# Turning the attention probabilities by DMA instead of TensorE in two attentions of a four-layer kernel

## The diff under test

The eight (`wide(0)`) or four (`wide(1)`) transposes of PE in a step are replaced by two transposing DMAs issued from SP, which work on f16 halves that are made ahead of the turn.

- ACT makes the high halves from the exponentials by a copy with the reciprocal as its scale, one for each of four heads (`probs_hi`); DVE makes the low halves from the same in one operation for each head (`probs_lo`). `normalise`, `pT_hi`, `pT_lo` and `probs_T` are gone; the reciprocal stays (`inverse`).
- SP waits for the high halves and issues their turn, then waits for the low halves and issues theirs (`turn_probs`). The halves have one buffer (the tile `hid`, seen as f16). The result has one buffer in `wide(0)` and two that alternate in `wide(1)`. Weight loads of a step stand behind the step's turns in SP's queue (`wide_loads`); before they stood alone.
- Keys and values are projected two units ahead instead of one, into two alternating banks (KV and PT0); one more of them stands in each prologue.
- In `wide(1)` `attend` of unit s−1 moves to the end of PE's step s, and `out_proj`, `out_hi`, `out_lo` and `add` one step later (`LATE`); it has one more step.
- The orders of the queues change with it. ACT in `wide(0)`: `soft`, `out_hi`, `probs_hi`, `kT_hi`, `keys`, `queries`, `roots`. DVE in `wide(0)`: `maxima`, `add`, `inverse`, `out_lo`, `probs_lo`, `kT_lo`, means, `queries`, `refine` with `keys`, weight piece. `sum_q` stands one step later for PE; the weight pieces of `wide(1)` one step earlier for ACT, and for DVE in the middle of a step.

The core of the diff:

```diff
+            def turn_probs(n, s):
+
+                U = n * UNITS + s
+                runs = HPG * TILES[n]
+                if U:
+                    sp.wait_ge(w_attn, U if n == 0 else max(U - 1, UNITS))
+                at = p_turned_slot(s, TILES[n])
+                sp.wait_ge(w_phi, U + 1)
+                sp.dma_start_transpose(pT_flat[:, at:at + runs * S].rearrange("p (r t) -> p r t", r=runs),
+                                       p16[:, 0:runs * S]).then_inc(w_turned_hi, 16)
+                at += runs * S
+                sp.wait_ge(w_plo, U + 1)
+                sp.dma_start_transpose(pT_flat[:, at:at + runs * S].rearrange("p (r t) -> p r t", r=runs),
+                                       p16[:, runs * S:2 * runs * S]).then_inc(w_turned, 16)
...
+            for n in range(2):
+                for s in range(UNITS):
+                    turn_probs(n, s)
+                    for k in wide_loads(n, s):
+                        load_item(k)
...
                 def attend(U, s):
-                    pe.wait_ge(w_plo, U)
-                    if s + 4 < UNITS:
-                        pe.wait_ge(w_meanq, U + 5)
+                    pe.wait_ge(w_turned_hi, 16 * U)
+                    pe.wait_ge(w_turned, 16 * U)
...
-                def probs_T(U, s):
-                    pe.wait_ge(w_pnorm, U + 1)
-                    if s >= 1:
-                        pe.wait_ge(w_plo, U)
-                    pv = probs[:, s % 2, 0:HPG * width].rearrange("p (h j t) -> p h j t", h=HPG, j=tiles)
-                    for j in range(tiles):
-                        for h in range(HPG):
-                            mm = pe.transpose(bank[PT0 + j][:, h * S:(h + 1) * S], pv[:, h, j, :], ident)
-                    mm.then_inc(w_probsT, 1)
...
+                    def probs_hi():
+
+                        if s < UNITS:
+                            act.wait_ge(w_inv, U + 1)
+                            if U:
+                                act.wait_ge(w_turned_hi, 16 * U)
+                            for h in range(HPG):
+                                pr = probs[:, par, h * width:(h + 1) * width].rearrange("p (j t) -> p j t", j=tiles)
+                                op = act.activation(p_part(0, h, tiles), pr, ACT.Copy, scale=inv_total[:, par, h:h + 1])
+                            op.then_inc(w_phi, 1)
...
+                    def probs_lo():
+
+                        if s < UNITS:
+                            dve.wait_ge(w_phi, U + 1)
+                            if U:
+                                dve.wait_ge(w_turned, 16 * U)
+                            for h in range(HPG):
+                                pr = probs[:, par, h * width:(h + 1) * width].rearrange("p (j t) -> p j t", j=tiles)
+                                op = dve.scalar_tensor_tensor(p_part(1, h, tiles), pr, inv_total[:, par, h:h + 1],
+                                                              p_part(0, h, tiles), ALU.mult, ALU.subtract)
+                            op.then_inc(w_plo, 1)
...
                 def project_kv(U, s):
-                    b, sl = (s + 1) % B, (par_a + (s + 1) // B) % 2
+                    b, sl = (s + 2) % B, (par_a + (s + 2) // B) % 2
...
+                    if s < UNITS - 4 and tiles == 1:
+                        sum_q(U - 1, s - 1)
+                    if s >= 1 and not LATE[n]:
                         attend(U, s)
...
+                    if s >= 1 + LATE[n]:
+                        out_proj(U - LATE[n], s - LATE[n], 0)
+                        out_proj(U - LATE[n], s - LATE[n], 1)
...
+                    if LATE[n] and 1 <= s <= UNITS:
+                        attend(U, s)
```

More of the change, by code:

```diff
@@ L171, in wide_pieces, with loads_in, wide_loads @@
     return []
+TILES, LATE = (2, 1), (0, 1)
+def loads_in(n):
+    loads = {}
+    for s in range(-1, UNITS + 1):
+        for k, p in wide_pieces(n, s):
+            if p == PIECES - 1 and k + 2 < len(ITEMS):
+                loads[k + 2] = s + 1
+    return loads
+WIDE_LOADS = [loads_in(n) for n in range(2)]
+FIRST_LOAD = [min(t) for t in WIDE_LOADS]
+def wide_loads(n, s):
+    return [k for k in sorted(WIDE_LOADS[n]) if min(WIDE_LOADS[n][k], UNITS - 1) == s]
 DOWN_LATE = [(FP - 1) * B - 2, (FP - 1) * B - 1, FP * B - 4, FP * B - 3, FP * B - 2, FP * B - 1]
@@ L1046, in wide @@
                 sum_q(U - 2, -2)
-                for s in range(UNITS + 1):
+                for s in range(UNITS + 1 + LATE[n]):
                     step(s)
@@ L1419, in query_root, with keys_of @@
                     root(chain, 0, 4)
+                def keys_of(u):
+                    for j in range(tiles):
+                        act.activation(squares[:, (4 + j) * P:(5 + j) * P], kv_bank(u)[:, 2 * j * P:(2 * j + 1) * P],
+                                       ACT.Square, accum_out=sumsq[:, j:j + 1])
+                    kv = kv_bank(u)[:, 0:tiles * 256].rearrange("p (j s) -> p j s", j=tiles)
+                    act.activation(v_hi[:, u % 4, 0:width].rearrange("p (j s) -> p j s", j=tiles), kv[:, :, P:2 * P],
+                                   ACT.Copy, scale=UNSCALE).then_inc(w_vhi, 1)
                 def prologue():
@@ L1510, in step, with keys_T @@
+                    def keys_T():
+                        if s < UNITS - 1:
+                            act.wait_ge(w_kT, U + 2)
+                            act.activation(kT_hi[:, 0:width], kv_bank(s + 1)[:, 0:width], ACT.Copy).then_inc(w_khi, 1)
                     if tiles == 2:
                         soft()
+                        out_hi()
+                        probs_hi()
+                        keys_T()
                         keys()
-                        out_hi()
+                        if s + 5 < UNITS:
+                            queries(s + 5)
```

269 lines of the change are left out of this document (142 added, 127 removed).

## The computation

```python
kv = concatenate([context, latents], axis=1)     # layer 1: 256 keys; layer 3: the context alone, 128 keys
q, k, v = heads(latents @ Wq), heads(kv @ Wk), heads(kv @ Wv)
q, k = rms_norm(q, q_norm_w), rms_norm(k, k_norm_w)
scores = einsum('bhgqd,bhkd->bhgqk', qg, k) * scale     # 4 query heads share a key head; layer 3 adds a mask
probs = softmax(scores)
out = einsum('bhgqk,bhkd->bhgqd', probs, v) @ Wo
```

## The kernel as it stood

| | us |
|---|---|
| median of three runs (2320.05 to 2321.43) | 2320.05 |
| the profiled execution | 2319.4 |
| its span | 2316.9 |
| PE busy in it | 2142.1 (92%) |
| DVE busy | 1707.7 (74%) |
| ACT busy | 1254.7 (54%) |
| POOL busy | 206.8 (9%) |

### One profiled run, no edit

One profiled execution on the slowest core, in us unless ns is written; L12 is line 12 of the kernel. 1 busy time (PEld: TensorE's weight loads), 2 busy tenths in 40 slices (PEclk: granted clock), 3 DMA queues, 4 the chain that ended last, 5 costly groups with the idle time before them and its releaser, 6 DMA issues.

```text
span 2316.9 us, 40947 instructions
## 1 busy us (share of the span) xinstructions
PE 2142.1 (92%) x15200; PEld 1272.1 (55%) x15200; DVE 1707.7 (74%) x4395; ACT 1254.7 (54%) x3529; POOL 206.8 (9%) x211
## 2 busy tenths in 40 slices
PE   4888999999999999999976798999899999999878
PEld 2554444556666666666653455444565555556444
DVE  6677555777777777777768676757788888888873
ACT  3665211466666666666642565334667676666521
POOL 3762000000000000000000354000000000000010
PEclk9999999999999999999988998999999999999989
DMA  4000112010010001000000000111001111011000
GB/s 185 20 11 18 56 38 72 37 46 19 29 46 19 28 20 42 33 19 10 28 19 19 20 20 20 55 64 46 24 23 46 35 41 46 20 47 41 19 1 37
DMA packets 10709, 82.16 MB, mean 35 GB/s; under 512 B 1424, under 2 KB 1424, under 8 KB 3088
## 3 DMA queue, kind: packets, MB, share of 16 engines
q1 hardware_dynamic: 10512, 79.54, 9.5%
HBM read 77.44 MB, written 2.10 MB: 34 GB/s over the span
## 4 chain that ended last, share of the span: by engine, by line
PE 78%; DVE 12%; ACT 4%; issue 3%; POOL 1%; DMA 0%; SPq 0%; ACTq 0%; DVEq 0%; POOLq 0%
PE bank L566 68%; PE bank L951 3%; PE bank L957 2%; PE bank L677 1%; PE bank L967 1%; ACT probs L1472 1%; DVE wa_lo L1625 1%; DVE stats L1648 1%; DVE xnT_lo L1689 1%; PE bank L693 1%; PE bank L694 1%; DVE xn L1678 1%; DVE probs L2095 1%; DVE negmax_n L1805 1%; DMA raw<-in_w_qkv_dram 0%
## 5 line engine op out<-in xcount | busy, mean ns | idle before, releaser
L566 PE MATMUL bank<-xnT_hi,wa_hi 128*128 128x512 f16 x736 | 278.9, 379 | 4.0 <-PE bank L566 2.7
L566 PE MATMUL bank<-xnT_hi,wa_lo 128*128 128x512 f16 x736 | 278.9, 379 | 0.0
L566 PE MATMUL bank<-xnT_lo,wa_hi 128*128 128x512 f16 x736 | 278.9, 379 | 0.0
L1472 ACT ACTIVATE probs<-bank,negmax,rms_r 128x256 f32<-128x256 f32 x256 | 141.1, 561 | 189.8 <-DVE negmax L2068 189.8
L566 PE MATMUL bank<-wo_hi,oT_hi 128*128 128x512 f16 x576 | 222.4, 386 | 15.6 <-DVE oT_lo L2107 14.7
L566 PE MATMUL bank<-wo_hi,oT_lo 128*128 128x512 f16 x576 | 222.1, 386 | 0.0
L566 PE MATMUL bank<-wo_lo,oT_hi 128*128 128x512 f16 x576 | 222.0, 385 | 0.0
L566 PE MATMUL bank<-wa_hi,xnT_hi 128*128 128x512 f16 (+3 forms) x640 | 203.7, 324 | 5.6 <-DVE xnT_lo L1689 2.4
L566 PE MATMUL bank<-wa_lo,xnT_hi 128*128 128x512 f16 (+3 forms) x640 | 203.5, 323 | 0.0
L566 PE MATMUL bank<-wa_hi,xnT_lo 128*128 128x512 f16 (+3 forms) x640 | 203.3, 323 | 0.0
L566 PE MATMUL bank<-wa_lo,ctxT_hi 128*128 128x256 f16 x576 | 158.1, 275 | 0.0
(11 more groups left out here) (280 smaller groups left out, 5630.5 us busy)
## 6 DMA issues: line engine op xcount, KB each, us to landing
raw<-in_w_qkv_dram SPq DMA_DIRECT2D x18, 1536.0 KB, 6.6
raw<-in_w_out_dram SPq DMA_DIRECT2D x18, 1024.0 KB, 4.9
raw<-in_w_ffn_dram SPq DMA_DIRECT2D x15, 1024.0 KB, 4.8
raw<-in_w_ffn0d_dram SPq DMA_DIRECT2D x7, 512.0 KB, 3.6
x<-in_x_dram SPq DMA_DIRECT2D x4, 512.0 KB, 5.5
expert_b<-in_expert_b_dram SPq DMA_DIRECT2D x1, 2048.0 KB, 9.5
raw<-in_w_ffn3b_dram SPq DMA_DIRECT2D x2, 1024.0 KB, 4.7
out_dram<-x SPq DMA_DIRECT2D x1, 2048.0 KB, 6.3
```

The source lines that it names most:

```text
L566: mm = pe.matmul(dst, l, r, start=start and k == 0, stop=stop and k == n - 1)
L1472: op = act.activation(probs[:, par, h * width:(h + 1) * width], src, ACT.Exp, bias=negmax[:, par, h:h + 1], scale=scale, accum_out=total[: ...
```

## A guess before measuring

The prediction took PE to bound both wide attentions; −38 us in wide 0, −41 in wide 1 and +6 at the ends made −73, from 2320.05 to 2247 us. Its case's own range was 2225 to 2270, the overall range 2222 to 2400.

## Timing with the edit

Change in run time: -3.5%.

The changed kernel takes 2238.75 us (median of four runs, 2237.42 to 2241.83) against 2320.05 before: a ratio of 0.9651, with a 95% interval of 0.9634 to 0.9668. The forecast was 2247.0. Its profiled execution took 2241.83 us, of which 2240.0 are the span.

The account below looks back on a forecast made before the run.

Parts of the forecast that it names:

- The DVE-ACT ring: Wide 0: DVE and ACT, working in turn, become the bound at 11.00 or 11.27 us a step, mean 11.13; −38 us.
- costed at nothing: Wide 0: the four probs_lo operations, 1.3 us, run while ACT does keys and queries, so they add nothing.
- Wide 1: Second attention: four transposes (0.44 us) and PE's v_lo wait (0.25) go, step 8.83 to 8.14 us; −41 us.
- The turns: Transposing DMAs: 256 KB lands after about 2.6 us, holding the engines 1.0; SP needs some 0.46 to issue one.
- s: Time one turn holds the DMA engines in wide 0, taken at 1.0 us.
- The low end: Transposing DMAs cost what an ordinary load does, 1.0 us of engines; 32-byte pieces would take 4.1, 2-byte packets 65.
- rival 2: Turns move 128x128 blocks one after another, 1.6 us each, 12.8 us a turn, about 3690 us in all; chance 0.08.
- The second ring: Wide 0: attend, out_hi, probs_hi, both turns and landing take 5.3 + 2s us; the longer ring from s = 2.9.
- Ends: Extra key projections in the prologues (2.6 + 1.3 us) and each stage's longer last unit (+1 each): together +6 us.
- The sum: Whole kernel: −38 − 41 + 6 = −73 us from the median 2320.05, giving 2247 us.
- Rivals 1: The turns' queue takes PE's place in wide 0, 13.5 us a step at s = 4.1, 2386 us, slower; chance 0.22.
- rival 3: DVE takes PE's place as bound in wide 1, nothing won there, 2288 us; chance 0.08.

Follow-up runs that it names:

- extra matmul: Changed kernel with one more 0.216 us matmul ahead of each of the 59 query projections in the steps, in both attentions: 2251.41 us.
- moved piece: Changed kernel with wide 0's DVE weight piece moved from the step's end to behind the next step's residual add: 2218.83 us.
- added operation: Changed kernel with one more DVE operation of probs_lo's size in each step of wide 0, into a tile nobody reads: 2263.87 us.
- the tie: Changed kernel with wide 1's turn_k waiting again for the v_lo of the same step, at its new place: 2322.13 us.
- doubled turns: Changed kernel with every turn issued twice, the second time into a spare tile, and every wait counting both: 2288.61 us.
- the run without the piece: Changed kernel with every turn issued twice and wide 0's weight piece moved behind the add: 2268.39 us.

## Review

### Why the prediction was right, and where its steps were off

**The DVE-ACT ring.** Right as mechanism and nearly as size: 11.00 or 11.27 by the kind of piece, 11.10 and 11.37 measured. By terms, start to start in the step shown: maxima 1.52, exponentials 2.18, out_hi 0.48, probs_hi 1.59, kT_hi and keys 1.03, queries up to qh_lo 1.78, qh_lo, Newton, kn and v_lo 1.92, piece 0.60, together 11.10. Two terms are off, probs_hi (1.52 forecast) and queries (1.68), and out_hi gave back 0.05. Wide 0 won 38.8 us instead of 38. The extra matmul that wide 0 took for nothing shows that PE doesn't bound it; the moved piece shows that the piece stands in the ring.

**probs_lo "costed at nothing".** The cover that this step counted on was not there, though that hardly hurt the sum. Four operations take 1.59, not 1.3, and kT_lo, the means and qT_lo stand behind them on DVE, 1.07 more, until qh_lo. So DVE's own way from the end of probs_hi to qh_lo is 2.66 us and meets ACT's within 0.1 us. I had compared probs_lo alone with ACT's 2.41 and left out what is queued behind it. The added operation cost its full 0.40.

**Wide 1.** 8.14 forecast, 8.19 measured, −43.8 against −41, and PE full, as the extra matmul confirms. The −0.25 for the lost wait, the price of that wait in the old order, fits the sum; no run takes it apart from the transposes. It is not what the keys two units ahead are worth in the new one: there the tie costs 1.25 a step. (The tie that I put back stands ahead of the whole out_proj; before, turn_k stood in its middle. So this is the price of the tie at its new place.)

**The turns.** Taken at 2.6 us to landing, measured 3.1; s taken at 1.0, SP's hold 1.24 and up to 1.6 in a row; SP's issue was taken at 0.46 us by the ordinary loads of the earlier trace rows. The prediction also feared a weight load beside a turn; the run with one turn a step shows turns delayed beside "instruction" packets, not beside weight loads. The low end was the right one to take: the packets are of 256 bytes, not the 32 or 2 of the other two. Nor do blocks cost 1.6 us each, one after another: the eight of a turn moved in 1.4 us together, which ends rival 2 (12.8 us a turn). The trace shows a turn mostly at 215 GB/s, half of what the ordinary load reached. By the Trainium skill's price for a 128x128 block by DMA, 1309 ns in "VectorE: DVE Perf Modes", section "The three transpose paths", eight blocks in a row would take 10.5 us (an estimate); the trace, with 1.4 us for all eight, does not bear that out. What "Advanced Engine Details and Errata" of the Trainium skill, section "X-Bar Transpose (TRN2)", says, that these DMAs are as fast as ordinary ones, with 350 to 400 GB/s expected, does not agree with the trace either, which shows some 215 and at most 288 in the slices above.

**The second ring.** 5.3 + 2s, deciding at s = 2.9, was too short by about half a us: attend to probs_hi 1.99 instead of 2.13, but probs_hi with its hops 1.77 instead of 1.62, and 1.95 + 0.09 instead of 1.6 to land and start, 5.8 together. With doubled turns (2s = 5.58) the formula gives 10.9, the parts 11.39, the run without the piece 11.44. Where it passes the DVE-ACT ring is then s = 2.7. It also does not act alone: with doubled turns and the weight piece in its place probs_hi starts later than this ring asks for, and the step is 11.79; the ring over two steps that I give for it is not tested. The forecast never met this, since the turns are short enough, by 1.17 us at attend.

**Ends.** +6 forecast, +5.7 for all that lies outside the steps. That these meet is partly luck: 5.3 lie ahead of wide 0's first reciprocal, where the changed kernel and its variants differ among themselves by up to 3.1 us (467.7 to 470.8), −2.4 between the two attentions and 2.8 behind the second. No run separates the forecast's terms there.

**The sum.** Of the −73, the steps gave −82.6 in place of −79 and the rest +5.7, which by spans is −76.9. The median fell by 81.3, since the profiled execution of the changed kernel was the slowest of its four by up to 4.4 us. Rivals 1 and 2 fell with the turns' size, rival 3 because DVE's 7.5 us a step stays under PE's 8.19. Two slips of the prediction changed nothing: its own terms put the low end of the range at 2228, not 2225, and the weight pieces of wide 1 stand a step earlier for ACT and in the middle of a step for DVE, not "a step later".

### What to carry to other kernels

Write down every ring that a change leaves, its length and its slack, and for "hidden" work add up both ways to the point where they meet, with all that is queued behind it: here the cover was used up to within 0.1 us. The idle time of a wait is not what the tie behind it costs: the tie of wide 1 showed 0.25 us a step in one order, and set the step, 1.25 us longer, in another. Where a ring has just passed another engine's floor, look for work in it that fits in one of its own waits; the weight piece moved into DVE's wait was worth 20 us, until PE's floor was met.

### What the hardware showed beyond that

A transposing DMA between SBUF tiles held SP for about 1.24 us at 32, 128 and 256 KB and about 1.9 at 512 KB (medians), 1.27 to 1.6 from one to the next in a row, while ordinary loads at the start were issued every 0.46. A turn of 256 KB moved in 1.4 us as 1024 packets of 256 bytes, and landed 3.1 us after its issue.

Some holds were longer, up to 2.3 us in the changed kernel. There all 16 holds above 1.45 us have a 16 KB packet of queue q8 under way, which the profile calls "instruction"; of the 240 shorter ones 8 have. With doubled turns it is 41 of 44 against 31 of 468. So long holds and these packets come together; no edit here moves the packets, so that they cause the holds is not shown.
